# Cold edge buckets padded to single tiles of 128, one owner per tile, and the cold list cut in fours

**Profile.** One profiled execution on the slowest core, in us unless ns is written; L12 is line 12 of the kernel. 1 busy time (PEld: TensorE's weight loads), 2 busy tenths in 40 slices (PEclk: granted clock), 3 DMA queues, 4 the chain that ended last, 5 costly groups with the idle time before them and its releaser, 6 DMA issues. The chain is left out here.

```text
span 2791.1 us, 52462 instructions
## 1 busy us (share of the span) xinstructions
PE 2298.5 (82%) x13931; PEld 2048.3 (73%) x13931; DVE 1289.2 (46%) x3729; ACT 947.4 (34%) x2790; POOL 1267.4 (45%) x1325
## 2 busy tenths in 40 slices
PE   6999869988959766777567775678765999999999
PEld 4899868887858635777457775477663899999988
DVE  8799967876444353343434434334435512110121
ACT  5799978874002241000220000400003323323322
POOL 1477647773004354777337775177770011111051
PEclk9999989999859978999789997889986799999999
DMA  3100023332129833333223333143340579999821
GB/s 83 42 3 4 19 66 104 103 104 58 33 67 333 282 109 110 104 104 105 47 88 104 105 105 77 54 111 104 104 103 3 154 250 330 325 326 328 279 85 59
DMA packets 238318, 347.28 MB, mean 124 GB/s; under 512 B 55463, under 2 KB 187512, under 8 KB 237816
## 3 DMA queue, kind: packets, MB, share of 16 engines
q1 hardware_dynamic: 175366, 195.80, 21.7%
q0 software_dynamic: 59584, 146.82, 19.3%
q10 hardware_dynamic: 3250, 3.20, 0.4%
HBM read 306.68 MB, written 38.59 MB: 124 GB/s over the span
## 5 line engine op out<-in xcount | busy, mean ns | idle before, releaser
L852 POOL DMA_INDIRECT z_or_messages<-h_rows,agg_idx x672 | 638.3, 950 | 317.1 <-issue 190.4
L883 PE MATMUL ps<-z_or_messages 128*128 128x125 f32 x2688 | 381.4, 302 | 195.6 <-DMA z_or_messages<-h_rows,agg_idx 143.0
L883 PEld LDWEIGHTS ps<-z_or_messages 128*128 128x128 f32 x2688 | 360.1, 214 | 218.6 <-issue 148.4
L1533 POOL DMA_INDIRECT moe_room<-h_rows,moe_inverse x112 | 105.6, 943 | 555.7 <-PE ps L1623 391.9
L825 ACT CAST agg_idx<-slots 128x4 int32 (+1 forms) x233 | 45.8, 196 | 896.7 <-PE ps L883 475.6
L910 DVE TENSOR_TENSOR h_features<-h_features,ps 128x250 f32 x336 | 139.2, 414 | 399.7 <-PE ps L883 322.8
L1792 ACT ACTIVATE moe_room<-ps,moe_b 128x128 f32<-128x128 f32 x560 | 163.1, 367 | 364.0 <-PE ps L1635 363.8
L1635 PE MATMUL ps<-moe_room 128*128 128x128 f32 x2240 | 272.9, 277 | 5.8 <-issue 3.5
L1635 PEld LDWEIGHTS ps<-moe_room 128*128 128x128 f32 x2240 | 260.5, 193 | 12.6 <-issue 7.4
L852 POOL DMA_INDIRECT agg_room<-h_rows,agg_idx x224 | 215.2, 961 | 108.6 <-issue 65.2
L1647 PE MATMUL ps<-moe_room 128*128 128x256 f32 x1120 | 260.9, 380 | 0.9 <-issue 0.7
(11 more groups left out here) (317 smaller groups left out, 3577.3 us busy)
## 6 DMA issues: line engine op xcount, KB each, us to landing
moe_room<-in_L_ffn_W1p_dram SPq DMA_DIRECT2D x56, 1024.0 KB, 6.3
moe_room<-in_L_ffn_W2p_dram SPq DMA_DIRECT2D x56, 1024.0 KB, 7.2
moe_room<-in_L_ffn_w_dram SPq DMA_DIRECT2D x112, 256.0 KB, 4.8
expert_out<-moe_room SPq DMA_DIRECT2D x112, 128.0 KB, 5.3
z_or_messages<-h_rows,agg_idx POOLq DMA_INDIRECT x672, 2.8
h_rows<-moe_xn SPq DMA_DIRECT2D x10, 625.0 KB
h_rows<-layer_rows SPq DMA_DIRECT2D x48, 128.0 KB, 1.7
agg_room<-h_rows,agg_idx POOLq DMA_INDIRECT x224
```

The lines of the kernel that those rows point to most:

```text
L852: self.pg.nc.gpsimd.indirect_dma_start(self.G[:, k, :], None, self.pg.H, bass.IndirectOffsetOnAxis(ap=self.idx[:, k:k + 1], axis=0)).then_ ...
L883: last = nc.tensor.matmul(out[:, c, :], self.G[:, k, c * 128:(c + 1) * 128], self.S[:, k, :], start=(u == 0), stop=(u == PAIR - 1))
```

**Timings so far.**

| what | before |
|---|---|
| median of 3 runs | 2795.62 us (2793.62 to 2797.3) |
| the profiled execution | 2793.18 us, span 2791.1 us |
| TensorE busy | 2298.5 us (82%) |
| VectorE busy | 1289.2 us (46%) |
| GpSimd busy | 1267.4 us (45%) |
| ScalarE busy | 947.4 us (34%) |
| sorting: permute products L454, 1792 of them | 231.3 us busy, first start 109.5, last 340.5 |
| sorting: scatters L613, 176 of them | last start 339.9 |
| sorting: load of the slot table L570 | starts 342.10 |
| node stage, first and last gather | 358.9 and 663.8 |
| three feature stages, first and last gather | 1075.0 and 2090.9 |

**Task.**

```python
src = jax.random.randint(..., (50000,), 0, 3125, jnp.int32)
dst = (3125 * jax.random.uniform(..., (50000,)) ** 2.0).astype(jnp.int32)

def _L0_gnn_ref(x, W, bias, edge_row, edge_col, edge_val):
    h = x @ W
    msgs = h[edge_col] * edge_val[:, None]
    agg = jax.ops.segment_sum(msgs, edge_row, num_segments=N_NODES)
    return agg + bias

def _L1_gnn_ref(...):                       # row, col = src, dst
    h = x @ W_in + b_in
    for l in range(N_LAYERS):               # 3
        msgs = edge_weight[:, None] * h[col]
        pooled = jax.ops.segment_sum(msgs, row, num_segments=N_NODES) + h
        ...
```

**Modification.** A cold bucket is now padded to one tile instead of a pair, and the cold list to four tiles instead of 16; hot buckets keep their pairs. Each cold tile has an owner of its own, a product of its own in half a bank of PSUM, and an addition of its own. The owners are read four at a time, ahead of every four tiles. The number of full rounds is rounded down, and one to three fours that are left run after the rounds. The slot table goes from 560 columns filled to 528, and the permute products from 280 columns to 264.

```diff
-COLD_TILES = (E + NT * (PAIR * SLOT - 1)) // SLOT
+COLD_TILES = (E + NT * (SLOT - 1)) // SLOT + FOUR - 1
...
-EDGE_TILES = (E + EB * (PAIR * SLOT - 1)) // SLOT + ROUND - 1
+EDGE_TILES = (E + NT * (SLOT - 1) + GROUPS * NT * (PAIR * SLOT - 1)) // SLOT + FOUR - 1
...
-COLD_ROUNDS, HOT_ROUNDS = -(-COLD_TILES // ROUND), -(-HOT_TILES // HR)
+COLD_ROUNDS, HOT_ROUNDS = COLD_TILES // ROUND, -(-HOT_TILES // HR)
...
-                tile_starts(nc, step, buf, EB, split=(NT, ROUND))
+                tile_starts(nc, step, buf, EB, split=(NT, FOUR))
...
-    BANKS = 4
+    BANKS = 8
...
+    def last_fours(self, eng, n, rest, body):
+
+        for q in range(ROUND // FOUR - 1):
+            with eng.If(rest > q):
+                body(n, q)
...
-        for pair in (2 * q, 2 * q + 1):
-            pe.wait_ge(self.s_hot, ROUND * i + (ROUND + PAIR * (pair + 1)))
-            pe.wait_ge(self.s_acc, PAIRS * i + pair + 1)
-            out = self.target(pair)
+        for k in range(4 * q, 4 * q + 4):
+            pe.wait_ge(self.s_hot, ROUND * i + (ROUND + k + 1))
+            pe.wait_ge(self.s_acc, ROUND * i + (k // 2 * 2 + 2))
+            out = self.target(k)
...
                 for c in range(KD):
-                    for u in range(PAIR):
-                        k = PAIR * pair + u
-                        last = nc.tensor.matmul(out[:, c, :], self.G[:, k, c * 128:(c + 1) * 128],
-                                                self.S[:, k, :], start=(u == 0), stop=(u == PAIR - 1))
+                    last = nc.tensor.matmul(out[:, c, :], self.G[:, k, c * 128:(c + 1) * 128],
+                                            self.S[:, k, :], start=True, stop=True)
...
-    def add(self, dve, i, pair, own):
-        nc, t = self.pg.nc, PAIRS * i + pair
-        dve.wait_ge(self.s_mm, PAIRS + 1 + t)
+    def add(self, dve, i, k, own):
+        nc, t = self.pg.nc, ROUND * i + k
+        dve.wait_ge(self.s_mm, ROUND * i + (ROUND + k // 2 * 2 + 2))
         dve.wait_ge(self.s_acc, self.BANKS + t)
...
-            for h in range(2):
-                own = self.owners(i, h)
-                for q in (2 * h, 2 * h + 1):
-                    self.add_four(dve, i, q, own)
-
-    def add_four(self, dve, i, q, own):
-        for pair in (2 * q, 2 * q + 1):
-            self.add(dve, i, pair, own[pair % (PAIRS // 2)])
-            for k in (PAIR * pair, PAIR * pair + 1):
-                self.onehot(dve, i + (k + 8) // ROUND, (k + 8) % ROUND)
+            for q in range(4):
+                self.add_four(dve, i, q)
+
+    def add_four(self, dve, i, q):
+        own = self.owners(i, q)
+        for k in range(4 * q, 4 * q + 4):
+            self.add(dve, i, k, own[k % FOUR])
+            self.onehot(dve, i + (k + 8) // ROUND, (k + 8) % ROUND)
...
                 rounds(dve, extra, 0, HOT_ROUNDS, hot_list)
                 rounds(dve, both, 0, BOTH_ROUNDS, both_lists)
                 rounds(dve, n, both, COLD_ROUNDS, cold_list)
+                agg.last_fours(dve, n, rest, lambda i, q: agg.add_four(dve, i, q))
```

More of the change, by code:

```diff
@@ L18 @@
 from concourse import mybir
-from contextlib import ExitStack, contextmanager
+from contextlib import ExitStack, contextmanager, nullcontext
 fp32 = mybir.dt.float32
@@ L60 @@
 SPAN = 4
-COLD_ROUNDS, HOT_ROUNDS = -(-COLD_TILES // ROUND), -(-HOT_TILES // HR)
+COLD_ROUNDS, HOT_ROUNDS = COLD_TILES // ROUND, -(-HOT_TILES // HR)
 BOTH_ROUNDS = min(COLD_ROUNDS, HOT_ROUNDS)
-FIRST, COLD, HOTTER, BOTH, EXTRA, PAIRS_FIRST = range(6)
+FIRST, COLD, REST, BOTH, EXTRA, PAIRS_FIRST = range(6)
 SCATTERED = 176
@@ L114, in sem, with owners_at @@
         return handle
+    def owners_at(self, first, n):
+        first = self.nc.s_assert_within(first, 0, COLD_PAD - n, skip_runtime_bounds_check_because=(
+            "the cold list's tiles lie inside the tables of their owners for any inputs"))
+        return bass.ds(first, n)
     def pairs_at(self, first, n):
@@ L184, in tile_starts @@
     ti, tf, start = buf["ti"], buf["tf"], buf["start"]
-    step(nc.vector.tensor_scalar(ti[:, 0:B], buf["ps_all"], float((PAIR if split else 1) * SLOT - 1), None, ALU.add))
+    step(nc.vector.tensor_scalar(ti[:, 0:B], buf["ps_all"], float(SLOT - 1), None, ALU.add))
+    if split:
+        step(nc.vector.tensor_scalar(ti[:, split[0]:B], buf["ps_all"][:, split[0]:B], float(PAIR * SLOT - 1), None,
+                                     ALU.add))
     step(nc.vector.tensor_scalar(ti[:, 0:B], ti[:, 0:B], 7, None, ALU.arith_shift_right))
     if split:
-        step(nc.vector.tensor_scalar(ti[:, 0:B], ti[:, 0:B], -PAIR, None, ALU.bitwise_and))
+        step(nc.vector.tensor_scalar(ti[:, split[0]:B], ti[:, split[0]:B], -PAIR, None, ALU.bitwise_and))
     step(nc.vector.tensor_copy(tf[:, 1:B + 1], ti[:, 0:B]))
@@ L582, in _ @@
                 step(g.iota(pg.moe_tiles[:], [[1, MOE_TILES]], base=0, channel_multiplier=0, **f))
-                step(g.iota(pg.tiles[:], [[PAIR, EDGE_PAIRS]], base=0, channel_multiplier=0, **f))
+                step(g.iota(pg.tiles[:], [[1, HOT_ROUNDS]], base=0, channel_multiplier=0, **f))
                 step(g.iota(perm.tile_row[:], [[1, EDGE_PAD]], base=0, channel_multiplier=0, **f))
@@ L681, in _ @@
                                     starts[0:n, s:s + 1], None, ALU.is_ge).then_inc(s_later, 1)
+                dve.wait_ge(s_base, len(SETS))
+                v.tensor_scalar(later_cold, perm.tile_row[0:NT, 0:COLD_PAD], starts[0:NT, 0:1], None,
+                                ALU.is_ge).then_inc(s_later, 1)
                 dve.wait_ge(s_oh, EB)
@@ L686, in _ @@
                     if b == LISTS_AT:
[L687 to L690, removed]
+                        list_at, end, whole = buf["start"][0:1, NT:NT + 1], buf["start"][0:1, EB:EB + 1], buf["ti"][0:1, 0:1]
@@ new lines, in _ @@
+                        count = lambda k: pg.lists[:, k:k + 1]
+                        step(v.tensor_copy(count(FIRST), list_at))
+                        step(v.tensor_scalar(count(PAIRS_FIRST), list_at, 1.0 / PAIR, None, ALU.mult))
+                        step(v.tensor_scalar(count(COLD), whole, 4, None, ALU.arith_shift_right))
+                        step(v.tensor_scalar(count(REST), whole, 2, None, ALU.arith_shift_right))
+                        step(v.tensor_scalar(count(REST), count(REST), 3, None, ALU.bitwise_and))
@@ L691, in _ @@
                         step(v.tensor_tensor(row1[:, 0:1], end, list_at, ALU.subtract))
-                        step(v.tensor_scalar(rounds_at[:], pg.tiles[:, 0:HOT_ROUNDS], float(HR // PAIR), row1[:, 0:1],
-                                             ALU.mult, ALU.is_lt))
+                        step(v.tensor_scalar(rounds_at[:], pg.tiles[:], float(HR), row1[:, 0:1], ALU.mult, ALU.is_lt))
                         step(v.tensor_reduce(row1[:, 1:2], rounds_at[:], AXIS.X, ALU.add))
-                        step(v.tensor_copy(pg.lists[:, HOTTER:HOTTER + 1], row1[:, 1:2]))
@@ L696, in _ @@
[L696 to L699, removed]
+                        step(v.tensor_copy(row1[:, 2:3], count(COLD)))
+                        step(v.tensor_tensor(row1[:, 3:4], row1[:, 1:2], row1[:, 2:3], ALU.min))
@@ L700, in _ @@
+                        step(v.tensor_copy(count(BOTH), row1[:, 3:4]))
+                        step(v.tensor_tensor(count(EXTRA), row1[:, 1:2], row1[:, 3:4], ALU.subtract))
                     dve.wait_ge(s_pre, b + 1)
@@ L758, in _ @@
                         t += 1
-                pe.wait_ge(s_later, len(SETS))
+                pe.wait_ge(s_later, len(SETS) + 1)
                 pe.wait_ge(s_took, EB)
                 for s, (first, n) in enumerate(SETS):
-                    nc.tensor.matmul(ps_own, pg.ones[0:n, :], later[0:n, s, :], start=(s == 0),
-                                     stop=(s == len(SETS) - 1))
                     last = nc.tensor.matmul(ps_hot, hop[0:n, s:s + 1], later[0:n, s, :], start=(s == 0),
                                             stop=(s == len(SETS) - 1))
-                last.then_inc(s_own, 1)
+                nc.tensor.matmul(ps_own, pg.ones[0:NT, :], later_cold, start=True, stop=True).then_inc(s_own, 1)
                 for t in range(t, NT + 1):
@@ L826, in stage, with stage_last @@
         self.pg.nc.scalar.copy(self.key[:, four, :], self.pg.slots[:, cols, 0:2]).then_inc(self.s_key, 1)
[L828 to L835, removed]
+    def stage_last(self, act, n, rest, staged):
+        for f in range(staged, 5):
+            with act.If(rest > f - 2) if f > 1 else nullcontext():
+                self.stage(act, n + f // 4, f % 4)
+    def last_fours(self, eng, n, rest, body):
+        for q in range(ROUND // FOUR - 1):
+            with eng.If(rest > q):
+                body(n, q)
     def rounds_in_spans(self, eng, n, first, ahead, body):
@@ L843, in rounds_in_spans, with gather_four, gathers, gather_round @@
                     body(o * SPAN + s + first)
[L845 to L857, removed]
+    def gather_four(self, pool, i, q):
```

(98 more changed lines are left out.)

24 lines of the change are left out of this document (12 added, 12 removed).

**Effect.** Slower: a run takes 0.6% more time than it did.

The changed kernel takes 2813.83 us (median of 5, 2811.69 to 2815.2) against 2796.47 us before (median of 5, 2793.62 to 2800.41). The ratio is 1.006, with a 95% interval of 1.0045 to 1.0075: 0.6% slower. I had forecast 2784 us.

What follows compares the result with a forecast made beforehand. The prediction took GpSimd's gathers to bound the feature stages and VectorE to become the node stage's bound. Feature stages -39 us, node stage +29 and sorting -2 summed to -12 us, 2784 us, range 2757 to 2812 us.

Steps and rivals of the forecast that it cites:

- 39 us gained in three feature stages: Feature stages: 12 gathers fewer per layer, 15 us, less 2 us for last-four code and longer final additions, three times.
- 2 us in the sorting: Sorting: the narrower slot table shortens the permute products, but scatters end at the same moment, so 2 us gained.
- 29 us lost in the node stage: Node stage: a third lone hot round and 52 slower fours plus a last one end it about 29 us later.
- 212 cold tiles, 13 rounds and one four: Cold list per aggregation: about half the 25 buckets drop from ten tiles to nine, so 212 tiles instead of 224.
- The feature stages are bound by GpSimd's gathers, and VectorE's added work fits into its idle time: Feature stages: gathers take 1.25 us per tile; VectorE idles 121 us before its additions, so doubled ones (0.41 us each) fit.
- One more lone hot round costs 18 us: Node stage: three instead of two of 16 hot rounds run alone; two took 36 us, so one more costs 18.
- A four of the node stage takes 4.5 us of VectorE, 0.7 to 0.8 more for two additions and 0.3 more for half a read, about 5.5 us: Node stage: VectorE's work per four grows past the 5.0 us a four took before and becomes the bound.
- The last four costs 4 us: Node stage: the one four left after the full rounds adds 4 us to the 286 us of 52 fours.
- The matrix products that sort the edges (permute products) and the scatters end together, so only 2 us are won in the sorting: Sorting: a narrower slot table shortens the products, but scatters end at the same moment, so only 2 us counted.
- The strongest way to the other side: Node stage: VectorE without slack, fours of 6.0 us or more, 216 tiles, about 2822 us; slower by over 0.2%: 0.24.

**Why the prediction was wrong.**

The prediction was a gain of 12 us, from 39 us gained in three feature stages and 2 us in the sorting, less 29 us lost in the node stage. The kernel lost 0.6% (2813.83 against 2796.47 us). A four is below the work for four cold tiles, in the node stage with its share of hot tiles.

**The main cause** is the node stage, where VectorE now sets the pace; it took 406.0 us instead of 321.6. In it VectorE adds the product of each cold tile, where it added one per pair, and reads four owners ahead of every four tiles, where it read four ahead of every eight. A four went from 4.95 to 6.40 us, which is 55.8 of the 84.4 us lost (52 fours in 332.9 us, 56 in 277.1). With half the cold additions left out and the reads kept, a four took 5.37 us and the kernel 2756.37 us. With the additions kept and the owners read once per 16 tiles, a four took 5.67 us and the kernel 2774.11 us. With both cuts a four took 4.88 us, the node stage 316.7 us and the kernel 2729.81 us. So the two together are the whole loss of rate. The other losses of the stage are a third round in which hot tiles run alone (14.0 us) and its end (14.5 us), told below.

**Step by step.**

- *212 cold tiles, 13 rounds and one four.* Right: the changed kernel makes 212 gathers per aggregation where it made 224.
- *The feature stages are bound by GpSimd's gathers, and VectorE's added work fits into its idle time.* Right. Each went from 290.5 to 276.3 us, 14.2 us for a forecast of 13. Gathers still come every 1.25 us, and VectorE idles 98 us of 230 before its additions. The new way has a price: with single-tile buckets but the list padded to 16 tiles, so to 224 again, a feature stage took 294.1 us, 3.6 us more than before with as many tiles. So on top of single-tile buckets, cutting the list in fours pays 17.8 us per stage. Buckets of pairs with a list cut in fours were not run.
- *One more lone hot round costs 18 us.* It cost 14.0 us (49.8 for three against 35.8 for two).
- *A four of the node stage takes 4.5 us of VectorE, 0.7 to 0.8 more for two additions and 0.3 more for half a read, about 5.5 us.* This is the step that failed. The mechanism, that VectorE becomes the bound, was right, and each size was too small:
  - The 4.5 us took all time in which VectorE waited for TensorE as free, 29.5 us over 56 fours. Of these, 7.9 us fell once, ahead of the stage's first cold addition. When VectorE sets the pace, the old sequence needs about 4.9 us by an estimate that lets costs add up: 5.37 us with half the additions, less half a read of about 1 us. So a four of 4.95 us had under 0.1 us of slack, not 0.45. Timed by VectorE's own additions it had none: 5.48 us less half of 1.05 makes 4.96, and a four took 4.93. Part of what the profile puts down to TensorE seems to cover reads: in the kernel before, a four had 0.31 us of issue ahead of its first hot addition (17.5 us over 56 fours); with half the additions, where VectorE waits for TensorE only 5.2 us after the start of the stage, it has 0.59 us (30.9 over 52).
  - The two additions cost 1.03 us (6.40 - 5.37), not 0.7 to 0.8. VectorE's busy time in this stretch rose only from 219.6 us over 56 fours to 239.5 us over 52, 0.68 us per four. The rest is pause: issue ahead of the hot additions is 0.32 us per four larger than with half the additions (47.7 against 30.9 us over 52). One short one-hot now stands between the last cold addition and the read of hot owners, where two stood; whether that makes the pause longer was not tried.
  - Half a read cost about 0.5 us, not 0.3. Three of four reads left out saved 0.73 us per four.

  The forecast also took the 56 fours before as 279 us, where their starts give 277.1. Over 52 fours the rate alone is 47 us worse than forecast (0.9 us each), which is more than the whole miss of 34 us in the profiled spans.
- *The last four costs 4 us.* The end of the stage, from the last hot product to the next stage, grew by 14.5 us (5.7 to 20.2). With both cuts it took 9.8 us, so about 4 us are the last four, as forecast, and some 10 us come with the additions and reads. VectorE had fallen behind: it finished its hot work some 11 us after TensorE's last hot product began, where it took some 2 us before. Then it stood idle for 6.0 us at the end of the loops, against 3.4 us before, and the last four took 3 us. What the 6.0 us are was not tried; a kernel with whole rounds and no last four has the same 6.05 us there.
- *The matrix products that sort the edges (permute products) and the scatters end together, so only 2 us are won in the sorting.* Wrong, to the good, and not foreseen: the node stage starts 10.1 us earlier. The products of 264 columns took 220.9 us against 231.3 for 280, and the scatters, which I took as fixed, also ended 11 us earlier (last start 328.7 for 339.9), since each took 1.00 us on average instead of 1.07. VectorE's instructions beside them shortened too. No run separates which of the two gave way to the other.

The strongest way to the other side was named as fours of 6.0 us or more in the node stage, with 216 tiles in the list, and 2822 us. It had the right place and nearly the time; there were 212 tiles, and the fours alone did it, at 6.40 us.

The Trainium skill's page "Perfetto Trace Analysis", section "Sequencer Loop", says that engine instructions are pushed into a queue, while control instructions are carried out by the sequencer itself. The trace agrees: each read stands in the sequencer's records as a load (0.344 us for four cold owners, 0.532 us for two hot ones) with register work around it, and VectorE mostly idles 0.46 to 1.12 us ahead of the addition that uses it.

**What to carry to other kernels.**

Waits that an almost full engine spends on its neighbour are not all slack: some fall once, at the start of a stage, and some seem to cover costs that come out when it sets the pace, such as register reads. Here 0.5 us of seeming slack per 5 us step was under 0.1 us. Price a change to helper code in every stage that calls it: the same edit gained 14 us in each stage where VectorE idled, and lost 84 us in the one stage where it did not. A register read that addresses depend on should be counted like an instruction of about 1 us on an engine without slack. Placing one-hots or other work that needs no owner between the read and its use is the next thing to try; no run here did.

**What the runs showed of the hardware that was not expected.**

- Reading owners into registers cost VectorE about 1 us per read of four in the stage that it paces (39 reads left out of 52 shortened that stage by 40.5 us), though the load itself is 0.344 us. Reading eight at once made the load 0.604 us and the pause 2.0 us on average, against 0.75 us for four, and the kernel slower: 2826.53 us against 2813.83.
- Cutting the width of one VectorE operand in the sorting from 560 to 528 columns came with shorter instructions of other forms too, beside GpSimd's scatters. These groups, from 100 to 340 before and from 100 to 330 after, show a one-hot of unchanged 128 columns go from 342 to 289 ns, and a scatter from 1071 to 1002 ns:

```profile
L613 POOL DMA_INDIRECT payloads<-pay_st,idx_st x176 | 188.6, 1071 | 136.6 <-DMA idx_st<-slot_i 85.4 <-issue 51.2
...
L425 DVE TENSOR_SCALAR permute_room<-col,place_f 125x128 f32<-125x128 f32 x224 | 76.5, 342 | 15.2 <-PEq L447 7.8
```

```profile
L624 POOL DMA_INDIRECT payloads<-pay_st,idx_st x176 | 176.4, 1002 | 137.8 <-DMA idx_st<-slot_i 90.3 <-issue 47.5
...
L435 DVE TENSOR_SCALAR permute_room<-col,place_f 125x128 f32<-125x128 f32 x224 | 64.7, 289 | 13.8 <-PEq L457 7.5 <-PE ps L464 0.9
```

The longer mean comes from a part of them: of the 224 one-hots before, 171 take 0.29 us and 53 take 0.52 us, and each of the 53 starts 0.62 to 0.65 us after a scatter does. After the change one of 224 takes over 0.45 us. With 544 columns, in the kernel with the list padded to 16 tiles, the one-hot took 287 ns and the scatter 1.04 us. So the two engines seem to hold each other up where their instructions meet at this offset. The Trainium skill's page "SBUF — State Buffer", section "SBUF: two separate sides", says that they share a pair of ports to SBUF under an exclusive lock for a whole instruction, if VectorE's instruction runs in a two-port mode, or has two SBUF inputs beside a GpSimd instruction that reads SBUF. That would fit these lengths, but no run here takes the scatters away from VectorE's work or shows the mode, so that the narrower operand freed the ports is not shown.
